# GAT layer on a dense adjacency: two orderings in the start, a value pitch of 288 bytes, and wider transfers in blocks 1 to 4

**Trace summary.** One profiled execution on the slowest core, in us unless ns is written; L12 is line 12 of the kernel. 1 busy time (PEld: TensorE's weight loads), 2 busy tenths in 40 slices (PEclk: granted clock), 3 DMA queues, 4 the chain that ended last, 5 costly groups with the idle time before them and its releaser, 6 DMA issues.

```text
span 685.1 us, 23499 instructions
## 1 busy us (share of the span) xinstructions
PE 611.6 (89%) x10438; PEld 607.2 (89%) x10438; DVE 554.8 (81%) x915; ACT 569.9 (83%) x583; POOL 328.5 (48%) x366
## 2 busy tenths in 40 slices
PE   0129989999999999999999999999998999989993
PEld 0018989999999999999999999999998999989993
DVE  7989898888787888887788779887776687868885
ACT  4239899899897998799788998799799987799940
POOL 6859995299425553264336433364335532321002
PEclk9999999999999999999999999999999999999997
DMA  8999999999999999999999999999999999999940
GB/s 174 102 106 107 96 107 107 107 107 107 108 107 107 118 107 107 118 107 107 118 107 107 107 107 118 107 106 108 117 107 107 107 107 118 107 107 107 117 46 19
DMA packets 72264, 72.93 MB, mean 106 GB/s; under 512 B 4320, under 2 KB 70240, under 8 KB 72160
## 3 DMA queue, kind: packets, MB, share of 16 engines
q0 software_dynamic: 69632, 67.13, 104.3%
q1 hardware_dynamic: 2528, 4.26, 1.8%
HBM read 270.60 MB, written 2.10 MB: 398 GB/s over the span
## 4 chain that ended last, share of the span: by engine, by line
PE 77%; DVE 15%; ACT 4%; issue 2%; DMA 1%; POOL 0%; DVEq 0%; ACTq 0%; POOLq 0%
PE acc L777 46%; PE acc L760 15%; PE turned L723 11%; PE turned L736 4%; ACT work L666 3%; DVE seen L986 2%; DVE work L982 2%; DVE work L981 2%; DVE h L869 2%; PE turned L796 1%; DVE mean L868 1%; DVE var L873 1%; DVE t_raw L879 1%; DMA x_all<-in_x 1%; DVE big L228 1%
## 5 line engine op out<-in xcount | busy, mean ns | idle before, releaser
L666 ACT ACTIVATE work<-s_row,t 128x1024 int8<-128x1024 f32 x448 | 469.3, 1152 | 25.2 <-DVE work L982 25.0
L777 PE MATMUL acc<-val,work 128*128 128x130 f16 x6144 | 387.2, 220 | 0.3 <-ACT last L689 0.3
L777 PEld LDWEIGHTS acc<-val,work 128*128 128x128 fp8e5 x6144 | 362.9, 97 | 0.6 <-ACT last L689 0.4
L463 POOL DMA_DIRECT2D edges<-in_adj x256 | 185.0, 737 | 249.9 <-PE turned L723 182.8
L981 DVE TENSOR_TENSOR work<-turned,work 128x512 int32<-128x512 int32 x224 | 153.8, 686 | 64.1 <-PE turned L723 37.1
L986 DVE TENSOR_TENSOR seen<-turned,seen 128x512 int32<-128x512 int32 x256 | 174.6, 682 | 0.0
L982 DVE SCALAR_TENSOR_TENSOR work<-work,turned 128x512 int32<-128x512 int32 x224 | 151.4, 676 | 0.0
L723 PE MATMUL turned<-ident_b,edges 128*128 128x128 bf16 x1536 | 117.9, 220 | 37.1 <-DMA edges<-in_adj 21.7
L723 PEld LDWEIGHTS turned<-ident_b,edges 128*128 128x128 bf16 x1536 | 97.7, 114 | 39.6 <-issue 33.3
L760 PE MATMUL acc<-val,work 128*128 128x130 f16 x2048 | 132.2, 222 | 0.0
L760 PEld LDWEIGHTS acc<-val,work 128*128 128x128 fp8e5 x2048 | 124.4, 99 | 0.0
(11 more groups left out here) (116 smaller groups left out, 216.0 us busy)
## 6 DMA issues: line engine op xcount, KB each, us to landing
edges<-in_adj POOLq DMA_DIRECT2D x256, 256.0 KB, 52.2
x_all<-in_x SPq DMA_DIRECT2D x4, 512.0 KB, 5.6
out<-last SPq DMA_DIRECT2D x7, 256.0 KB, 6.1
out<-last SPq DMA_DIRECT2D x1, 160.0 KB, 2.9
out<-last SPq DMA_DIRECT2D x1, 96.0 KB, 2.1
a_b<-in_L_gnn_a SPq DMA_DIRECT2D x1, 64.0 KB, 5.8
```

Of the source, the lines that this page charges most:

```text
L463: pool.dma_start(edges[:, v, g], adj_rows[:, b, g * PAIR:(g + 1) * PAIR, v * SCOLS:(v + 1) * SCOLS]).then_inc(pair_in[v][g], 16)
L666: ins = act.activation(side[:, :, c], s_row[:, b % 2], ACT.Sign, bias=t[:, chunk:chunk + 1], scale=1.0)
L777: ins = pe.matmul(acc[:, bank, o:o + 2 * W], mask[:, k * P:(k + 1) * P, c], (val1, val2)[m][:, u * PAIR + c, :], start=u == 0 and c == 0 a ...
```

**Starting point.**

| what | value |
|---|---|
| time, median of 3 runs | 685.52 us (684.19 to 685.69) |
| the profiled execution: its own time, its span | 687.0 us, 685.1 us |
| busy share of the span: PE, DVE, ACT, POOL | 89%, 81%, 83%, 48% |
| DMA, mean over the span | 106 GB/s written, HBM read at 398 GB/s |
| `adj` loads issued from 100 to 180 us: median time to landing | 38.8 us |
| the same, issued from 330 to 370 us | 56.7 us |

**Reference program.**

```python
h = jnp.maximum(_layernorm(x, axis=-1), 0.0)
wh1 = h @ a[:D, :]
wh2 = h @ a[D:, :]
e = wh1 + wh2.T
e = jnp.where(e > 0, e, 0.2 * e)
scores = jnp.where(adj > 0, e, MASK_VAL)
attention = jax.nn.softmax(scores, axis=1)
x = x + jax.nn.relu(attention @ h)
```

**Change tried.**

- Start, Pool: the products for t of quarters 1 to 3 wait until all four quarters are centred; the products for s wait for t, and the load of columns 3072 to 4095 of block 0 is issued ahead of them.
- Start, VectorE and ScalarE: the square root takes 1/D and eps as its scale and bias, so it needs only the sums; VectorE takes its reciprocal, then two of the dots for t, then the refinement of rstd, then the two other dots. `own_prod(3)` and `own_dots` move ahead.
- `val1` and `val2` get rows of 144 fp16 values (288 bytes), of which 130 are used as before.
- Blocks 1 to 4 are loaded by one row tile and 2048 columns at a time; before, and still in blocks 0, 5, 6 and 7, by two row tiles and 1024 columns. Each transfer still is 256 KB. A group of 8 such transfers (2048 columns of all rows) is issued when 8 units of the block before have been transposed, and TensorE waits for all 8 at its first unit.
- Pool's sums (`combine`, `attend`) keep their order, with the loads placed around them anew.

```diff
-        val1 = sb("val1", [NC, 2 * W], F16)
-        val2 = sb("val2", [NC, 2 * W], F16)
+        val1 = sb("val1", [NC, VAL_PITCH], F16)
+        val2 = sb("val2", [NC, VAL_PITCH], F16)
...
-        edges = sb("edges", [SUPERS, GTILES, PAIR, SCOLS], F8)
+        edges = sb("edges", [SUPERS // WIDE, TILES, WCOLS], F8)
...
+            def loads_wide(b, w):
+                pool.wait_ge(turn_done, (b - 1) * UNITS + (w + 1) * WIDE * SUB)
+                for k in range(TILES):
+                    pool.dma_start(edges[:, w, k], adj_rows[:, b, k, w * WCOLS:(w + 1) * WCOLS]).then_inc(wide_in[w], 16)
...
             prods(0)
             load(0, 1)
+
+            pool.wait_ge(centred, QUARTERS)
             prods(1)
             prods(2)
             prods(3)
             load(0, 2)
+            load(0, 3)
+            pool.wait_ge(t_ready, 1)
             prods_s(0)
             prods_s(1)
-            load(0, 3)
             load(0, 4)
...
-            act.wait_ge(var_ready, 1)
-            act.activation(std[:], var[:], ACT.Sqrt).then_inc(std_ready, 1)
+            act.wait_ge(var_read, QUARTERS)
+            act.activation(std[:], var[:], ACT.Sqrt, bias=eps[:, 0:1], scale=1.0 / D).then_inc(std_ready, 1)
...
             def turn_unit(b, u):
                 v, w = u // SUB, u % SUB
-                if w == 0:
+                if b in WIDE_BLOCKS:
+                    if u % (WIDE * SUB) == 0:
+                        pe.wait_ge(wide_in[v // WIDE], b * TILES * 16)
+                elif w == 0:
                     for g in range(GTILES):
-                        pe.wait_ge(pair_in[v][g], (b + 1) * 16)
+                        pe.wait_ge(pair_in[v][g], narrow(b) * 16)
...
-            v.wait_ge(var_read, QUARTERS)
-            v.tensor_scalar(var[:], var[:], 1.0 / D, EPS, ALU.mult, ALU.add).then_inc(var_ready, 1)
+            v.wait_ge(std_ready, 1)
+            v.reciprocal(quo[:], std[:]).then_inc(var_ready, 1)
...
-            for q in range(QUARTERS - 1):
+            for q in range(2):
                 dots(t_raw, prod_t, prod_t_ready, q)
             v.wait_ge(var_ready, 1)
-            v.wait_ge(std_ready, 1)
-            link(v.reciprocal(quo[:], std[:]))
+            link(v.tensor_scalar(var[:], var[:], 1.0 / D, EPS, ALU.mult, ALU.add))
...
-            link(dots(t_raw, prod_t, prod_t_ready, QUARTERS - 1))
+            dots(t_raw, prod_t, prod_t_ready, 2)
+            link(dots(t_raw, prod_t, prod_t_ready, 3))
...
             own_prod(2)
+            own_prod(3)
             v.wait_ge(ext_turned, 1)
...
-            own_prod(3)
             v.wait_ge(top_spread, 1)
...
+            own_dots(2)
+            own_dots(3)
             dots(s_raw, prod, prod_s_ready, 0)
-            dots(s_raw, prod, prod_s_ready, 1)
-            own_dots(2)
-            link(own_dots(3))
+            link(dots(s_raw, prod, prod_s_ready, 1))
```

More of the change, by code:

```diff
@@ L41 @@
 PAIRS_FROM = 6
+WIDE = 2
+WCOLS = WIDE * SCOLS
+WIDE_BLOCKS = [1, 2, 3, 4]
 BANK_PAIR = [0, 1, 2, 2, 3, 3]
@@ L46 @@
 PART = 8
-CONSTS = 4
+VAL_PITCH = 144
+CONSTS = 5
 DVE_PARTS = [0, 1, 3, 5]
@@ L129, in gat_layer @@
         low = sb("low", [1])
+        eps = sb("eps", [1])
         ones = sb("ones", [P])
@@ L200, in gat_layer @@
         dve_seq = sem("dve_seq")
+        wide_in = [sem(f"wide_in{w}") for w in range(SUPERS // WIDE)]
         pair_in = [[sem(f"pair_in{v}_{g}") for g in range(GTILES)] for v in range(SUPERS)]
@@ L243, in gat_layer @@
         row_m = small[:, 96:96 + G_TILES]
-        g_edges = edges[:].rearrange("p s g c n -> p (s g c n)")[:, 0:2 * G_TILES * G_QCOLS].bitcast(BF16).rearrange(
+        g_edges = edges[:].rearrange("p s k n -> p (s k n)")[:, 0:2 * G_TILES * G_QCOLS].bitcast(BF16).rearrange(
             "p (g c n) -> p g c n", g=G_TILES // PAIR, c=PAIR)
@@ L460, in _, with load @@
         def _(pool):
[L461 to L464, removed]
+            def load(b, v):
+                for g in range(GTILES):
+                    k, o = g * PAIR, v % WIDE * SCOLS
+                    pool.dma_start(edges[:, v // WIDE, k:k + PAIR, o:o + SCOLS],
+                                   adj_rows[:, b, k:k + PAIR, v * SCOLS:(v + 1) * SCOLS]).then_inc(pair_in[v][g], 16)
+            def loads_wide(b, w):
+                pool.wait_ge(turn_done, (b - 1) * UNITS + (w + 1) * WIDE * SUB)
+                for k in range(TILES):
+                    pool.dma_start(edges[:, w, k], adj_rows[:, b, k, w * WCOLS:(w + 1) * WCOLS]).then_inc(wide_in[w], 16)
             def loads(b, supers):
@@ L587, in _ @@
             pool_rest(6)
-            loads(1, (0,))
+            loads_wide(1, 0)
             pool_part(7)
             pool_rest(7)
-            loads(1, (1,))
-            loads(1, range(2, SUPERS))
+            for w in range(1, SUPERS // WIDE):
+                loads_wide(1, w)
             pool.wait_ge(coef_ready, 4)
[L594 to L597, removed]
+            for b in WIDE_BLOCKS[1:]:
                 if b == H_BLOCK + 2:
@@ L601, in _ @@
                 combine(b - 2)
-                loads(b, (1, 2))
+                loads_wide(b, 0)
+                if b == H_BLOCK + 1:
+                    normalise()
+                else:
+                    attend(b - 2)
+                loads_wide(b, 1)
                 if b == H_BLOCK + 1:
                     add_chunks()
-                else:
-                    attend(b - 2)
+                for w in range(2, SUPERS // WIDE):
+                    loads_wide(b, w)
+            for b in range(WIDE_BLOCKS[-1] + 1, NB):
+                loads(b, (0,))
+                combine(b - 2)
+                loads(b, (1, 2))
+                attend(b - 2)
                 loads(b, range(3, SUPERS))
@@ L712, in _, with narrow, piece_of @@
             pe.wait_ge(ident_set, 2)
+            def narrow(b):
+                return b + 1 - sum(wide <= b for wide in WIDE_BLOCKS)
+            def piece_of(v, k):
+                o = v % WIDE * SCOLS
+                return edges[:, v // WIDE, k, o:o + SCOLS].bitcast(BF16)
             def turn_unit(b, u):
                 v, w = u // SUB, u % SUB
-                if w == 0:
+                if b in WIDE_BLOCKS:
+                    if u % (WIDE * SUB) == 0:
+                        pe.wait_ge(wide_in[v // WIDE], b * TILES * 16)
+                elif w == 0:
                     for g in range(GTILES):
-                        pe.wait_ge(pair_in[v][g], (b + 1) * 16)
+                        pe.wait_ge(pair_in[v][g], narrow(b) * 16)
                 if b or u >= TURN_RING:
@@ L723, in turn_unit @@
                     ins = pe.transpose(turned[:, u % TURN_RING, k * P:(k + 1) * P],
-                                       edges[:, v, k // PAIR, k % PAIR, :].bitcast(BF16)[:, w:w + SUB * (P - 1) + 1:SUB],
+                                       piece_of(v, k)[:, w:w + SUB * (P - 1) + 1:SUB],
                                        ident_b[:])
@@ L736, in turn_pair @@
                         ins = pe.transpose(turned[:, u % TURN_RING, o:o + P],
-                                           edges[:, v, g, k, :].bitcast(BF16)[:, q:q + SUB * (P - 1) + 1:SUB],
+                                           piece_of(v, g * PAIR + k)[:, q:q + SUB * (P - 1) + 1:SUB],
                                            ident_b[:])
@@ L760, in add_pair @@
                                 ins = pe.matmul(acc[:, bank, o:o + 2 * W], mask[:, q, k, :, c],
-                                                (val1, val2)[m][:, (v * SUB + q) * PAIR + c, :],
+                                                (val1, val2)[m][:, (v * SUB + q) * PAIR + c, 0:2 * W],
                                                 start=v == 0 and q == 0 and c == 0 and idx % PER_BANK == 0,
@@ L777, in add_unit @@
                         ins = pe.matmul(acc[:, bank, o:o + 2 * W], mask[:, k * P:(k + 1) * P, c],
-                                        (val1, val2)[m][:, u * PAIR + c, :],
+                                        (val1, val2)[m][:, u * PAIR + c, 0:2 * W],
                                         start=u == 0 and c == 0 and idx % PER_BANK == 0,
@@ L864, in _ @@
             v.memset(low[:], LOW).then_inc(consts_set, 1)
+            v.memset(eps[:], EPS).then_inc(consts_set, 1)
             link(v.memset(seen[:], 0))
```

**After the run.** New time over old: 0.9905, so faster.

| kernel | median | range | ratio to before (95% interval) |
|---|---|---|---|
| before | 685.57 us | 684.19 to 685.69 | 1 |
| after | 678.82 us | 678.34 to 680.25 | 0.9905 (0.9889 to 0.9921) |

The kernel is 6.75 us faster. The profiled execution of after took 680.25 us by its own time, with a span of 678.1 us; the span of before was 685.1 us. The one of after is the slowest of its four: from 50 to 70 us its granted clock was 0.85 in the mean, a part of it at 1.2 GHz, behind a stretch from 35 to 50 us in which TensorE was busy for 3.33 us; before it was 1.00 from 50 to 70 us.

The account below looks back on a forecast made before the run. VectorE was taken to bound the start and TensorE the rest, with the DMA almost as slow behind it. 3.5 and 1.5 us off TensorE's path gave 685.5 - 5 = 680.5 us, range 675 to 686.

Parts of the forecast that it names:

- The pitch: TensorE's matmuls reading rows at 288 bytes: at most a nanosecond off each of 8192, 0 to 6 us, taken as 1.5.
- The start: Ahead of the first unit: it should start 2 to 6 us earlier, say 3.5, with half the gain lost again.
- The limit behind TensorE: DMA, 2.53 us a load: TensorE can run ahead by some 5 us, then waits for edges unless loads become faster.
- The wide transfers: DMA loads: runs of 2048 bytes halve the runs in 128 of 256 loads, giving 0 to 6 us, say 3.
- eight loads at once: Blocks 1 to 4: waiting for them takes about 9.5 us off the lead, leaving next to nothing in block 4.
- The slower outcome: From block 3 on: wide runs bring the DMA nothing, TensorE stalls for groups of eight; 688 us; slower by over 0.2%: 0.13.

**Why the prediction was right in the time and wrong in its terms.**

The time was forecast as 680.5 us, 675 to 686, and is 678.82 us. The main cause of the gain is the value rows 288 bytes apart: with them alone the kernel took 683.37 us (0.9963 of before), and with everything but them 685.57 us (0.9983), while all three parts together took 678.82 us (0.9905).

- The pitch was the term that was mis-sized. The prediction held at most a nanosecond a matmul for possible, put at 0 to 6 us in all (a nanosecond on each of 8192 matmuls would be 8.2 us), and took 1.5 us. Measured, from one unit of 32 matmuls to the next, are 2.29 to 2.26 us in blocks 0 to 5 and 2.32 to 2.26 in blocks 6 and 7, which is 192 x 0.03 + 64 x 0.06 = 9.6 us of TensorE's time; per matmul 0.03 us / 32 = 0.9 ns and 0.06 us / 32 = 1.9 ns. Adding the pitch to the two other parts took the kernel from a ratio of 0.9983 to 0.9905, which is 0.78%, some 5 us (by the medians 6.7). The traces say where the rest stayed: from the first transposes of block 1 to the last ones, where the shorter units make 8.6 us, the kernel became 5.3 us shorter (538.6 to 533.3): TensorE's waits in that stretch grew by 2.8 us, 0.8 of them for loads and 2.0 for VectorE, and 0.5 us stay open.
- The start was forecast at 3.5 us, with half of the gain lost again. The loss was named rightly and was larger: t came 8.0 us earlier, VectorE's two own products for s, now beside Pool's, took 7.74 us instead of 1.22 + 1.21, and 1.7 us were left in the trace. With the old start and the two other parts the kernel took 680.08 us, 1.3 us more than with the new one, a difference within the noise. The Trainium skill's page "SBUF — State Buffer", in its terms, says that VectorE and GpSimd share a port pair under a lock that an instruction holds to its end while the loser is fully blocked. The trace agrees in that VectorE's first product was held up until Pool's were done: it ended at 33.96 us, 1.1 us behind their end at 32.88, and took 6.61 us where 1.22 is its time alone. It doesn't show why that product lost: it had begun at 27.36 us, 0.8 us ahead of Pool's first.
- The limit behind TensorE was right: "TensorE can run ahead by some 5 us and then waits for edges, unless the loads become faster". With the pitch alone it waited for edges for 3.4 us from 420 us on and for 1.9 us more near the end, its last transposes started right after the last load had landed at 664.8 us, and 2.4 us of gain were left of the 9.6.
- The wide transfers were put at 3 us more of lead. The last load of block 4 lands 6.1 us earlier than before, of which 1.9 us stand already at the end of block 0 (91.0 to 92.9 us), so 4.2 us come from them. Without them, with the pitch and the new start, the kernel took 682.55 us. Without the pitch they give next to nothing: with wide transfers and the new start but rows of 260 bytes it took 685.57 us, a ratio of 0.9983 for both together, and the last load lay 7 us ahead of its use.
- That eight loads at once leave next to nothing in block 4 was right: two groups landed 0.1 us ahead of TensorE, which had waited 0.2 and 0.6 us for them. The slower outcome, waits from block 3 on, didn't come: the loads ran 1.1% faster (8.38 MB in 80 us, before 8.29), and in block 3 each group landed 4.1 us or more ahead of its use.

So 3.5 + 1.5 us became about 1.3 + 5: two errors in opposite directions. That the sum came so near is in part luck; what was seen rightly is that the loads would limit what a faster TensorE brings.

**What to carry to other kernels.**

When TensorE is busy for all of a stage, look at how far apart its matmuls start and whether all are equal: here 56 and 59 to 60 ns stood side by side, and a row pitch of a multiple of 16 bytes took that away for 3.5 KB of each partition. Before you make the engine that sets the end faster, read how much lead the one behind it has left (time to landing against the time until use): here only 2.4 us of 9.6 came through until the loads were made faster as well, and faster loads without the shorter matmuls, together with the new start, left the kernel at 685.57 us. A wait that keeps two engines apart pays only if the work that is moved meets no other work of the same kind later.

**What the runs showed of the hardware that was not expected.**

- A matmul of 130 fp16 columns took 56.7 ns to the next with value rows 272 or 288 bytes apart; with rows 260 or 264 bytes apart some took 56 ns and the others 59 to 60. All rows of the slow kind start in the same 16 bytes in which the row streamed in before them ended, which was found in the rows afterwards and tested by no run of its own. The Trainium skill's page "SBUF — State Buffer", section "Operand start alignment", asks for a start at a multiple of the element's size and says of its own runs that they timed nothing; every row here fulfils that, and yet the time differs by 5%.
- Transfers of one row tile by 2048 columns moved 1.1% more bytes in the same 80 us than those of two row tiles by 1024, at the same 256 KB each (without them, in a kernel otherwise the same but for Pool's order, it was 8.29 MB again), and Pool's instruction that issues one took 569 ns in the mean (128 of them), against 735 ns for the other shape.
